# GpSimd mixes the k and q weight columns and makes the k, q and v weight tails; column scales go into the copies from PSUM

**Profile.** The page is one execution under the profiler, slowest core; times in us unless marked ns, Lnnn a source line. Parts: engine busy times, 40 slices in busy tenths (PEclk is TensorE's granted clock), DMA queues, the critical chain, the costliest instruction groups (busy, mean ns, idle before and its releaser), DMA issues. The chain is left out here.

```text
span 911.1 us, 10292 instructions; the slowest of 8 cores (900.3 to 911.1 us)
## 1 busy us (share of the span) xinstructions
PE 802.6 (88%) x3348; PEld 426.7 (47%) x3348; DVE 698.7 (77%) x907; ACT 442.7 (49%) x749; POOL 581.1 (64%) x452
## 2 busy tenths in 40 slices
PE   3799889899988788999898969799879897999998
PEld 2543334334322223322222228687658785655455
DVE  5789998998999997999999993566763562655665
ACT  4555554655654454667566634342343221244353
POOL 3168878999999886789898855043333570265263
PEclk9789857889855795999999979899989998999799
DMA  7323562455187350260811019424332459346001
GB/s 234 79 73 98 135 142 51 132 140 137 47 171 220 79 142 1 61 114 24 168 29 35 2 48 297 152 70 141 113 104 70 151 141 256 76 99 159 1 1 47
DMA packets 69029, 96.51 MB, mean 106 GB/s; under 512 B 7024, under 2 KB 29808, under 8 KB 68976
## 3 DMA queue, kind: packets, MB, share of 16 engines
q1 hardware_dynamic: 68976, 95.86, 39.9%
HBM read 67.20 MB, written 24.90 MB: 101 GB/s over the span
## 5 line engine op out<-in xcount | busy, mean ns | idle before, releaser
L509 POOL TENSOR_TENSOR s_hc<-s_h,s_C_in 128x512 f32<-128x512 f32 x256 | 325.0, 1291 | 70.2 <-DVE s_h L883 60.0
L720 ACT ACTIVATE s_dt_ps<-s_dt_ps,s_negA 128x512 f32<-128x512 f32 x256 | 167.7, 661 | 123.4 <-PE s_dt_ps L1056 118.3
L866 DVE TENSOR_TENSOR s_dtxB<-s_dtx_ps,s_B_in 128x512 f32<-128x512 f32 x224 | 149.6, 668 | 23.9 <-PE s_dtx_ps L1075 15.7
L1056 PE MATMUL s_dt_ps<-s_both_in,s_spread 64*128 64x512 f32 x252 | 144.6, 575 | 23.3 <-DVE s_h L883 23.2
L883 DVE TENSOR_TENSOR_SCAN s_h<-s_dt_ps,s_carry,s_dtxB 128x512 f32<-128x512 f32 x128 | 160.9, 1270 | 5.1 <-issue 3.1
L883 DVE TENSOR_TENSOR_SCAN s_h<-s_dt_ps,s_dtxB 128x512 f32<-128x512 f32 x128 | 154.9, 1210 | 6.5 <-issue 6.4
L1075 PE MATMUL s_dtx_ps<-s_both_in,s_spread 64*128 64x512 f32 x252 | 131.8, 553 | 20.2 <-DVE s_dtxB L866 19.7
L1075 PEld LDWEIGHTS s_dtx_ps<-s_both_in,s_spread 64*128 64x128 f32 x252 | 49.9, 212 | 152.5 <-issue 76.3
L1471 POOL TENSOR_TENSOR s_w_tail<-s_raw,s_w_head 128x1536 fp32r<-128x1536 f32 x13 | 46.1, 3545 | 94.4 <-ACT s_w_head L1361 94.4
L1056 PEld LDWEIGHTS s_dt_ps<-s_both_in,s_spread 64*128 64x128 f32 x252 | 52.8, 209 | 77.6 <-DVE s_h L883 71.7
L1083 PE MATMUL s_y_ps<-s_hc,s_gather 128*32 128x512 f32 x512 | 84.2, 736 | 5.1 <-POOL s_hc L509 5.1
(11 more groups left out here) (355 smaller groups left out, 1497.9 us busy)
## 6 DMA issues: line engine op xcount, KB each, us to landing
both_s<-s_parts SPq DMA_DIRECT2D x28, 256.0 KB, 3.7
s_both_in<-both_s SPq DMA_DIRECT2D x28, 256.0 KB, 6.4
s_C_in<-C_s SPq DMA_DIRECT2D x28, 256.0 KB, 8.1
s_k_stack<-k_s SPq DMA_DIRECT2D x12, 512.0 KB, 8.4
k_s<-s_kq_out SPq DMA_DIRECT2D x8, 512.0 KB, 4.3
s_raw<-gate_w SPq DMA_DIRECT2D x13, 256.0 KB, 4.0
s_raw<-up_w SPq DMA_DIRECT2D x13, 256.0 KB, 4.5
s_raw<-down_w SPq DMA_DIRECT2D x13, 256.0 KB, 4.7
```

Of the source, the lines that this page charges most:

```text
L509: nc.gpsimd.tensor_tensor(hc[:, w % 8], h[:, w % 8], C_in[:, it % 2, v % 4], ALU.mult).then_inc(multiplied, 1)
L720: nc.scalar.activation(decay(w), decay(w), ACT.Exp, scale=negA[:, i:i + 1]).then_inc(exp_done, 1)
L866: nc.vector.tensor_tensor(dtxB[:, w % BRING], dtx_ps[:, POSITION[w] % 2], B_in[:, it % 2], ALU.mult).then_inc(b_done, 1)
L1056: nc.tensor.matmul(decay(w), spread[0:64, q], both_in[0:64, u, r, :], start=True, stop=True).then_inc(dt_ready, 1)
```

**Old kernel.**

| what | value |
|---|---|
| time before, median of 3 runs | 915.68 us (912.92 to 919.46) |
| the profiled execution: its time | 912.78 us |
| its span (slowest core, number 4) | 911.1 us |
| granted TensorE clock of that core, mean | 0.880 |
| TensorE busy (matmul) | 802.6 us, 88% |
| VectorE busy | 698.7 us, 77% |
| ScalarE busy | 442.7 us, 49% |
| GpSimd busy | 581.1 us, 64% |

**Reference program.**

```python
# gated MLP of the first layer, D_FF = 1408
mlp = jax.nn.silu(xn @ gate_w.T) * (xn @ up_w.T) @ down_w.T
...
# attention: 16 heads of 32 = 24 "std" + 8 "low" columns
s_std = jnp.sqrt(jnp.clip(w_std, 1e-08, None))
s_rec = jnp.sqrt(jnp.clip(w_rec, 1e-08, None))
col_scale = jnp.concatenate([jnp.repeat(s_std, Ds), jnp.repeat(s_std, Ds), jnp.ones((C,)),
                             jnp.repeat(s_rec, r), jnp.repeat(s_rec, r)])
fused = x @ (Wa * col_scale[None, :])
...
use_ra = (w_rec > THRESHOLD)[None, :, None, None]
q_tail = jnp.where(use_ra, K_low, Q_low)
k_tail = jnp.where(use_ra, Q_low, K_low)
Qf = jnp.concatenate([Q_std, q_tail], axis=-1)
Kf = jnp.concatenate([K_std, k_tail], axis=-1)
scores = jnp.einsum('bhtd,bhsd->bhts', Qf, Kf) / sqrt(D)
out = softmax(causal(scores)) @ V
y = out @ Wp
```

**Patch.** GpSimd takes from VectorE the mixing of the k and q weight columns and the tails of all extras. In GpSimd's program they stand ahead of the tail of the set of the same step. ScalarE splits an extra one step earlier than before, after the head of the gate-up product. The weights are no longer multiplied by the column scales; a factor per output channel is applied when k and q are copied from PSUM instead.

```diff
-    MIXES = 3
+    MIXES, SWITCHED = 2, 2
...
                     if kind == "qk":
-                        act.wait_ge(mixed, MIXES * (c + 1) + 1)
+                        act.wait_ge(mixed, SWITCHED + MIXES * (c + 1))
                         nc.scalar.activation(persist["k_head"][:, c, :], raw[:, slot, 0:DM], ACT.Copy)
                         nc.scalar.activation(persist["q_head"][:, c, :], raw[:, slot, DM:2 * DM], ACT.Copy).then_inc(extra_head, 1)
...
                             nc.scalar.activation(gu, gu_ps[:, 0, :], ACT.Silu).then_inc(sg_done, 1)
-                            if ("extra", n - NF - 2) in ITEMS:
-                                split_extra(n - NF - 2)
                             act.wait_ge(gu_done, m + 1)
                             if n >= NF:
                                 act.wait_ge(down_done, n - 1)
                             nc.scalar.activation(gu_head[:, gu_place(n), :], gu, ACT.Copy).then_inc(guh_done, 1)
+                            if ("extra", n - NF - 1) in ITEMS:
+                                split_extra(n - NF - 1)
+                            if t == UP - 1 and n + 2 < SETS:
+                                split_set(n + 2)
...
-                        if HIDDEN + 1 < n + 2 < SETS:
+                        if t + 1 < UP and HIDDEN + 1 < n + 2:
                             split_set(n + 2)
...
             @block.gpsimd
             def _(pool):
+                def mix_qk(c):
...
+                    pool.wait_ge(raw_loaded[slot], loaded)
+                    pool.wait_ge(mixed, SWITCHED + MIXES * c)
+                    nc.gpsimd.tensor_tensor(mix[:, 0], k_t, per_head(0), ALU.mult)
+                    nc.gpsimd.tensor_tensor(mix[:, 1], q_t, per_head(1), ALU.mult)
+                    nc.gpsimd.tensor_tensor(mix[:, 2], q_t, per_head(0), ALU.mult)
+                    nc.gpsimd.tensor_tensor(mix[:, 3], k_t, per_head(1), ALU.mult).then_inc(mixed, 1)
+                    pool.wait_ge(mixed, SWITCHED + MIXES * c + 1)
+                    nc.gpsimd.tensor_tensor(q_t, mix[:, 0], mix[:, 1], ALU.add)
+                    nc.gpsimd.tensor_tensor(k_t, mix[:, 2], mix[:, 3], ALU.add).then_inc(mixed, 1)
+
+                def tail_extra(n):
...
+                    pool.wait_ge(extra_head, n + 1)
+                    if kind == "qk":
+                        for name, i in (("k", 0), ("q", 1)):
+                            last = nc.gpsimd.tensor_tensor(persist[name + "_tail"][:, c, :], raw[:, slot, DM * i:DM * (i + 1)],
+                                                           persist[name + "_head"][:, c, :].bitcast(F32), ALU.subtract)
+                    else:
...
+                        last = nc.gpsimd.tensor_tensor(flat("v_tail"), raw[:, slot, 0:2 * DM], flat("v_head").bitcast(F32),
+                                                       ALU.subtract)
+                    last.then_inc(extra_ready, 1)
+
                 for n in range(FIRST_DOWNS, SETS):
+                    if ("extra", n - NF - 3) in ITEMS:
+                        if EXTRAS[n - NF - 3][0] == "qk":
+                            mix_qk(EXTRAS[n - NF - 3][1])
+                        tail_extra(n - NF - 3)
                     pool.wait_ge(w_head_done, split_count(n))
...
             @block.vector
-                def mix_qk(c):
...
-                    for w, factors in ((k_raw, s_sr), (q_raw, q_sr)):
-                        nc.vector.tensor_tensor(w[:, :, 0:STD], w[:, :, 0:STD], per_head(factors, 0, STD), ALU.mult)
-                        last = nc.vector.tensor_tensor(w[:, :, STD:HD], w[:, :, STD:HD], per_head(factors, 1, RA), ALU.mult)
-                    last.then_inc(mixed, 1)
...
-                        if ("extra", n - NF - 1) in ITEMS:
-                            if EXTRAS[n - NF - 1][0] == "qk":
-                                mix_qk(EXTRAS[n - NF - 1][1])
-                            tail_extra(n - NF - 1)
...
-                        nc.scalar.activation(kq_out[:, 0, n % SLOTS_KQ, :].bitcast(F32R), o_ps[:, n % 4, :], ACT.Copy).then_inc(copied, 1)
+                        nc.scalar.activation(kq_out[:, 0, n % SLOTS_KQ, :].bitcast(F32R), o_ps[:, n % 4, :], ACT.Copy,
+                                             scale=factor(n)).then_inc(copied, 1)
...
-                    nc.vector.tensor_tensor(kq_out[:, 1, slot, :].bitcast(F32R), o_ps[:, n % 4, :], kq_out[:, 0, slot, :],
-                                            ALU.subtract).then_inc(o_free[n % 4], 1)
+                    nc.vector.scalar_tensor_tensor(kq_out[:, 1, slot, :].bitcast(F32R), o_ps[:, n % 4, :], factor(n),
+                                                   kq_out[:, 0, slot, :], ALU.mult, ALU.subtract).then_inc(o_free[n % 4], 1)
```

More of the change, by code:

```diff
@@ L1247, in stage3 @@
         rstd = sb("rstd", [P, NS])
-        w_sr = sb("w_sr", [P, 2, HEADS])
-        s_sr = sb("s_sr", [P, 2, HEADS])
-        q_sr = sb("q_sr", [P, 2, HEADS])
+        w_rec = sb("w_rec", [P, HEADS])
+        col_scale = persist["col_scale"]
         use_ra = sb("use_ra", [P, 2, HEADS])
@@ L1340, in _ @@
                         sp.dma_start(norm2[:, :], d["norm2"].partition_broadcast(P)).then_inc(const_loaded, 16)
-                        for n, name in enumerate(("w_std", "w_rec")):
-                            sp.dma_start(w_sr[:, n, :], d[name].partition_broadcast(P)).then_inc(const_loaded, 16)
+                        sp.dma_start(col_scale[:, 0, :], d["w_col"]).then_inc(const_loaded, 16)
+                        sp.dma_start(w_rec[:, :], d["w_rec"].partition_broadcast(P)).then_inc(const_loaded, 16)
                     if ITEMS[i] == ("set", NF + 4):
@@ L1447, in _ @@
                             act.wait_ge(s_ready, 1)
-                            nc.scalar.activation(s_sr[:, :, :], w_sr[:, :, :], ACT.Sqrt).then_inc(s_ready, 1)
+                            nc.scalar.activation(col_scale[:, 0, :], col_scale[:, 0, :], ACT.Sqrt).then_inc(s_ready, 1)
                             nc.scalar.preload_act_table_set(SILUS)
@@ L1464, in _, with per_head @@
             def _(pool):
+                def per_head(n):
+                    return use_ra[:, n, :].unsqueeze(2).broadcast_to([P, HEADS, RA])
+                def mix_qk(c):
+                    slot, loaded = raw_of("extra", c)
+                    k_t, q_t = (raw[:, slot, DM * i:DM * (i + 1)].rearrange("p (h e) -> p h e", h=HEADS)[:, :, STD:HD] for i in range(2))
+                    mix = raw[:, slot, 2 * DM:3 * DM].rearrange("p (i h e) -> p i h e", i=4, h=HEADS)
+                    pool.wait_ge(raw_loaded[slot], loaded)
[7 more added lines that the diff above has]
+                    nc.gpsimd.tensor_tensor(k_t, mix[:, 2], mix[:, 3], ALU.add).then_inc(mixed, 1)
@@ new lines, in tail_extra @@
+                def tail_extra(n):
+                    kind, c = EXTRAS[n]
+                    slot, _ = raw_of("extra", n)
+                    pool.wait_ge(extra_head, n + 1)
[4 more added lines that the diff above has]
+                    else:
+                        flat = lambda name: persist[name][:, c:c + 2, :].rearrange("p c m -> p (c m)")
+                        last = nc.gpsimd.tensor_tensor(flat("v_tail"), raw[:, slot, 0:2 * DM], flat("v_head").bitcast(F32),
+                                                       ALU.subtract)
+                    last.then_inc(extra_ready, 1)
@@ L1553, in tail_u @@
                                             u0_head[:, :, cols].bitcast(F32), ALU.subtract).then_inc(u_tail_done, 1)
-                def per_head(buf, n, dims):
-                    return buf[:, n, :].unsqueeze(2).broadcast_to([P, HEADS, dims])
-                def mix_qk(c):
[L1561 to L1575, removed]
-                    for w, factors in ((k_raw, s_sr), (q_raw, q_sr)):
-                        nc.vector.tensor_tensor(w[:, :, 0:STD], w[:, :, 0:STD], per_head(factors, 0, STD), ALU.mult)
-                        last = nc.vector.tensor_tensor(w[:, :, STD:HD], w[:, :, STD:HD], per_head(factors, 1, RA), ALU.mult)
-                    last.then_inc(mixed, 1)
@@ L1581, in tail_extra @@
[L1581 to L1593, removed]
@@ L1595, in switches @@
                 def switches():
                     dve.wait_ge(const_loaded, 48)
-                    nc.vector.tensor_scalar(use_ra[:, 0], w_sr[:, 1], 0.1, None, ALU.is_gt).then_inc(mixed, 1)
+                    nc.vector.tensor_scalar(use_ra[:, 0], w_rec[:, :], 0.1, None, ALU.is_gt).then_inc(mixed, 1)
                     dve.wait_ge(mixed, 1)
-                    nc.vector.tensor_scalar(use_ra[:, 1], use_ra[:, 0], -1.0, 1.0, ALU.mult, ALU.add)
-                    nc.vector.tensor_scalar(w_sr[:, :, :], w_sr[:, :, :], 1e-8, None, ALU.max).then_inc(s_ready, 1)
+                    nc.vector.tensor_scalar(use_ra[:, 1], use_ra[:, 0], -1.0, 1.0, ALU.mult, ALU.add).then_inc(mixed, 1)
@@ L1603, in _ @@
+                    nc.vector.tensor_scalar(col_scale[:, 0, :], col_scale[:, 0, :], 1e-8, None, ALU.max).then_inc(s_ready, 1)
```

(11 more changed lines are left out.)

**After the run.** Run time went up by 3.4%.

The kernel after takes 946.26 us (median of 4 runs, 944.05 to 954.86) beside 915.18 us before: ratio 1.0336, 95% interval 1.0292 to 1.038. It is 31 us slower, where 22 us had been forecast. In the profiled execution the time is 944.8 us and the slowest core's span 942.9 us.

The account below looks back on a forecast made before the run. TensorE was taken to bound the MLP's second token half; six links of the new chain take 87 us instead of some 60, 27 us longer, less some 5 us: 22 us slower, 938 us, range 926 to 949.

Parts of the forecast that it names:

- The step that the added work lies on the path through the order, and not through GpSimd's speed: MLP's second token half: the orders of SyncE and GpSimd chain one set tail to the next, 27 us longer on TensorE's path.
- ScalarE's wait for the mixing lies within the same chain: MLP's second token half: ScalarE waiting for GpSimd's mix is part of the new chain; no separate size given.
- The durations of the new link: Set tail to set tail: loads 5.3 us, mix 2.8, heads 1.25, extra tails 2.6, set tail 3.5; with semaphores 15.7 us.
- Today six links take some 60 us: Kernel before, MLP's second token half: eleven set tails start 9.9 us apart on average, so six links take some 60 us.
- Some 5 us of lead and of waits given back come off: Steps around the new chain: some 5 us of lead and returned waits reduce the 27 us increase to 22 us.
- The waits on VectorE's product go: TensorE in the MLP's second token half: waits of 7.2 us for VectorE's gate-up product, behind the mixing, can be given back.
- The way to the other side, extras that run ahead of the set tails and about 906 us: Extras' loads and mixes run ahead of set tails, TensorE stays the limit, 10 us of waits go; faster by over 1%: 0.07.
- the copies with a factor change about nothing: Copies of k and q from PSUM: applying a factor there changes the time by about nothing.

**Why the forecast of slower was right, and what it mis-sized.**

The prediction said that the change would make one serial chain out of two, on the path of TensorE, and cost 22 us (938 us, 926 to 949). Measured were 31 us (946.26 us). Here a head is ScalarE's copy of weights to the narrower type and a tail what is left of them; a link runs from the end of one weight set's tail to the end of the next, and six links have an extra (a chunk of the k, q or v weights) in them.

**Main cause.** The change puts each extra in front of a weight set: in front of its tail in GpSimd's program, and of its head in ScalarE's. SyncE, which issues loads in order, holds the next extra's load behind the next set's, and that one waits for the set tail. So set tail, loads, mix, heads, extra tails and next set tail follow each other: 16.5 us in the trace for one link, where the kernel before had two chains side by side, its extras' one at 11.5 us. The six links take 93.5 us instead of 65.4, and TensorE waits 31.5 us for set tails instead of 2.7 us. It is shown by a run in which only SyncE's order of issue was altered, extra ahead of set: 916.53 us, the time of before (ratio 1.0004), with GpSimd's and ScalarE's work and order as in the kernel after.

**The step that the added work lies on the path through the order, and not through GpSimd's speed: right.** With all of the moved work on GpSimd but behind the set tail, and ScalarE's order as before, the kernel took 912.55 us. With ScalarE's order alone altered in the kernel before, and no work moved, it took 942.58 us.

**That ScalarE's wait for the mixing lies within the same chain: right, and short of the truth.** ScalarE's early split closes the chain on its own (942.58 us with mixing and extra tails still on VectorE), and GpSimd's order does too (ratio 1.0342 to before with ScalarE's put back in the kernel after). Either alone costs about what both cost.

**The durations of the new link: right but for the landing.** The mix was put at 2.8 us and took 2.5; heads 1.25 and 1.2; extra tails 2.6 and 2.5; set tail 3.5 and 3.4. The last load was to be issued 1.7 us after the set tail and to land 3.6 us later, 5.3 us in all. In the three links of k and q that have a set load ahead of it, it landed 9.4, 6.9 and 6.5 us after the set tail. It was issued after 2.6, 2.0 and 3.2 us, as a store of 1 MB stood between the loads in the first of them, and one issue took 1.7 us in the third; it landed 6.8, 4.9 and 3.3 us later. The v extras, put at 12.8 us a link, took 14.2, and their loads of 512 KB landed 5.8 us after issue. Six links came to 93.5 us instead of 87.

**"Today six links take some 60 us": mis-sized.** That was the mean spacing of eleven set tails, and four of the ten spacings have no extra in them. The six with extras took 65.4 us. This error, 5.4 us too low, and the one above, 6.5 us too low, nearly cancel: the six links grew by 28.1 us instead of 27.

**"Some 5 us of lead and of waits given back come off": the step that failed.** Nothing came off. Those waits of 7.2 and 2.7 us lay inside the stretch of 65.4 us and are in the difference already, and there was almost no lead to use up: in the kernel before TensorE began its steps on sets 13 to 19 only 0.05 to 2.8 us behind the ends of their tails, and the last of them 0.05 us behind, after a wait of 2.7 us. Of the 9 us between the forecast increase and the measured one, this term is 5, the six links 1, and the rest outside them 3, of which 1.2 us lie between the tails of sets 19 and 21 in the profiled cores; the cause of the rest is open.

**The waits on VectorE's product go: right.** They are 0 after. But they were worth little: the column scales moved into the copies alone, with mixing and tails left on VectorE, give 911.89 us, and the move of the rest to GpSimd in a good order gives 912.55 us. In that kernel the waits on the product are gone as well, but TensorE waits 10.0 us for set tails instead.

**The way to the other side, extras that run ahead of the set tails and about 906 us: right in kind, too good in size.** The run that issued the extras' loads first is that case. It took 916.53 us: on the slowest core its first link took 14.6 us and the other five 10.7 to 11.2 us each, and TensorE waited 15.9 us for set tails.

**That the copies with a factor change about nothing: right.** ScalarE's copy of 128 x 512 from PSUM goes from 598 to 687 ns and VectorE's tail from 690 to 750 ns, twelve of each, behind TensorE.

The clock does not add to the links. In the two traces:

```profile
635.20:646.70 11.50, 8.70 (x31) 6.66 (x31) 8.14 (x15) 3.63 (x5) 3.50 (x2) 0.85 0.39 115
```

```profile
653.90:670.40 16.50, 10.95 (x36) 8.48 (x36) 3.93 (x3) 3.64 (x5) 8.24 (x9) 0.81 0.27 80
```

The first line is one link of before, the second one of after: length, busy us of TensorE, its weight loads, VectorE, ScalarE and GpSimd, then the granted clock (0.81 is a mix of stretches at 2.4 and at 1.2 GHz). TensorE does some of its work at the lower clock in both. In the link of 16.5 us its 36 matmuls are 11 us busy and end 5.5 us before the next set's tail is ready, so a higher clock there would only lengthen the wait.

**What to carry to other kernels.**

When work moves to a less busy engine, compute the cycle of the loop, not the engine's load: follow one buffer from "freed" to "freed again" through every in-order program, the queue that issues loads among them, and see whether two loops that ran side by side now share a link. GpSimd was idle for 8 us in a link of 16.5, and the kernel still lost 31 us, of which another order of the loads gave 30 back. Put the work that can wait behind the work that frees a buffer, and let the load that is ready first be issued first.

**What the hardware showed.**

In the MLP's second half, in the traces of the kernels before and after, each VectorE operation with two SBUF inputs that starts during a GpSimd operation ends only after it. The first mixing operation in the kernel before, 128 x 128, took 3.02 us beside 0.28 us for its like, and ended at 658.30, just behind the set tail's end at 658.15. After, the tail of the gate-up product (0.69 us alone) took 3.1 to 3.3 us beside five set tails, while the product itself, which reads one input from PSUM, kept 0.69 us during GpSimd's extra tails. This agrees with the Trainium skill, GPSIMD Engine Reference, section Key points, which has GpSimd share its SBUF interfaces with VectorE's instructions of two SBUF inputs. In the kernel before, the 3 us lay in the extras' chain of 11.5 us; in the kernel after TensorE waited for neither.

GpSimd's tail of 128 x 512 took 1.27 us where VectorE took 0.69 us, 1.8 times as long, and its mixing operation of 128 x 128 0.41 us beside 0.28 us, 1.5 times. From start to start of two in a row it is 1.23 us beside 0.61 us, and 0.36 us beside 0.20 us. The Trainium skill, GPSIMD Engine Reference, section Engine selection, puts two-input operations at about twice VectorE's time; the spacings, 2.0 and 1.8 times, agree, and the durations are somewhat closer to each other.
